# A fused layer norm, FFN, attention, FFN kernel: TensorE transposes the second tile between the pieces of the first R and runs small identity matmuls between the first tile's transposes

## The chip, the cores and the metric

The kernel runs on all 8 cores of one Trainium2 chip. Each core works on two sequences of 2048 tokens by itself; nothing is exchanged between cores. The metric is the device time in microseconds of the slowest core.

## What is computed

The layer adds three blocks to its input, one after the other. `x` is 16 sequences of 2048 tokens with 1024 features; all weights are 1024 wide.

```python
x = x + 0.5 * ffn(layernorm(x), W_r, W_k, W_v, mu_r, mu_k)
x = x + attn(layernorm(x), qkv_w, qkv_b, gate_w, gate_b, ln_g, ln_b)
x = x + 0.5 * ffn(layernorm(x), W_r, W_k, W_v, mu_r, mu_k)

# ffn: x_prev is x shifted by one token
xr, xk = mu_r*x + (1-mu_r)*x_prev, mu_k*x + (1-mu_k)*x_prev
out = sigmoid(xr @ W_r.T) * (square(relu(xk @ W_k.T)) @ W_v.T)
# attn: causal linear attention with elu+1 features and a gated k
attn = tril(q @ k.T); out = (attn @ v) / (sum(q * cumsum(k)) + 1e-6)
```

## The kernel before, in words

A core's 4096 tokens are cut into 8 tiles of 512 tokens, and the three blocks give 24 positions p: 0 to 7 are the first FFN, 8 to 15 attention, 16 to 23 the second FFN. A tile has four blocks b of 128 tokens. The order of every engine's work is written out by hand; semaphores join the engines.

The input side of an FFN tile n runs so: SyncE loads the four blocks of x (`load_x`; the table `x_home` says into which buffer, `xp`, or `xs` in a part of `RA` or `RB`), VectorE takes `v_stats`, GpSimd computes `rstd`, VectorE writes the normalized `xn` (`v_normalize`). The tile is then turned to features by tokens, `xT`: for tile 0 TensorE transposes into PSUM, and ScalarE and VectorE copy out; for all others a DMA transpose on SyncE's queue does it (`transpose_block`, semaphore `d_xT`). Mixing with the previous token is a pair for each of 16 chunks: ScalarE scales the shifted `xT` (`act_mix`), VectorE adds (`v_mixing`, semaphore `v_mix`); chunks 0 to 7 make the input of K, 8 to 15 that of R. `u32` between the two has two buffers, so the third scale waits for the first sum. `v_prep(n)` is the stats and norms of the four blocks in turn.

TensorE computes for a tile K, R and V, each 64 matmuls of 128x128 by 128x512 in 8 groups, a group in one of the eight PSUM banks; `Banks.take` hands the banks out in turn and makes TensorE wait until the bank's last user has emptied it. K's groups are emptied by ScalarE (Relu, then a square, `act_ka`), R's by ScalarE's tanh, V's by VectorE's `v_gate`; `v_residual(p, b)` adds the result to a block of x that was loaded again (`load_xr`, three buffers `xr`), and `store` writes it. ScalarE's tanh of tile 1 into `th[g]` waits for VectorE's gate of tile 0.

At the start the order on TensorE is K(0), R(0), K(1), V(0), R(1), V(1), then K, R, V of each tile from 2 on. K(0) and R(0) go chunk by chunk over eight open banks, since their weights come in four pieces each on GpSimd's queue (`w_fk`, then x of tile 1, then `w_fr`, then `w_fv` whole). On VectorE, tile p's step `v_ffn` prepares tile p+2; in positions 0 and 16 it also prepares p+1. There the order is `v_prep(p+1)`, mixing of p+1 chunks 0 to 7 (in position 0 all 16), `v_prep(p+2)`, and only then the gates of p. On SyncE's queue the DMA transposes, loads and stores stand in one order; an entry that waits holds all behind it.

Of the kernel before, what the change touches and what calls it, by code (L numbers as in the profile page):

```python
# [15 lines left out]
T = 2048  # L16
# [8 lines left out]
NXR = 3  # L25
# [25 lines left out]
class Banks:  # L51
# [47 lines left out]
def build_program():  # L99
# [108 lines left out]

    def rows(p, b):
# [65 lines left out]
    def pe_k(t, p):  # L275
        if p == NT * 2:
            t.wait_ge(d_w2["w_fk"], 16)
        t.wait_ge(v_mix, 16 * ffn_no(p) + 8)
        for jc in range(8):
            pe_wx(t, ("K", p, jc), (wf1 if p < NT else wf2)["k"], jc, xkT)  # L280

    def pe_r(t, p):
        if p == NT * 2:
            t.wait_ge(d_w2["w_fr"], 16)
        t.wait_ge(v_mix, 16 * ffn_no(p) + 16)
        for g in range(8):
            pe_xw(t, ("R", p, g), (wf1 if p < NT else wf2)["r"], g, xrT)

    def pe_v(t, p):
# [92 lines left out]
    def load_xr(sy, q):  # L382
        p, b = divmod(q, 4)
# [13 lines left out]
    def store(sy, p, b):  # L397
        q = 4 * p + b
# [13 lines left out]

    def sync_ffn(sy, p):
        m = p + 2
        if p:
            for b in range(3):
                load_xr(sy, 4 * p + b)
        if p in (0, 2 * NT):
            if p:
                for b in range(3):  # L420
                    load_x(sy, m, b)
            for b in range(4):
                transpose_block(sy, p + 1, b)
            for b in range(3 if p else 0, 4):
                load_x(sy, m, b)
# [3 lines left out]
        transposes = m < NPOS and prepared_at(m) == p  # L429
        if p == 0:  # L430
            for b in range(4):
                transpose_block(sy, m, b)
        store(sy, p, 0)
        store(sy, p, 1)
        load_xr(sy, 4 * p + 3)
        store(sy, p, 2)
        if p and transposes:
# [4 lines left out]
        else:  # L442
            last_store(sy)
# [549 lines left out]
```

## Time and profile before

| what | value |
|---|---|
| time, median of 3 runs | 1408.17 us (1406.45 to 1450.51) |
| the profiled execution's own time | 1407.29 us |
| its span, first to last instruction, slowest core | 1405.7 us |
| spans of the eight cores | 1400.0 to 1405.7 us |
| mean granted TensorE clock of the cores | 0.989 to 0.993 |
| TensorE matmul busy | 1355.4 us (96%) |
| VectorE, ScalarE, GpSimd busy | 851.7, 603.5, 118.6 us |

The profile shows the slowest core. Times in the views below are microseconds from the start of the span. A timeline row is: start, duration, engine, line, operation, output<-input, count, and in brackets the idle time before it with what ended it. "DMA to landing" is the time from a DMA's issue to its completion. In matmul rows the duration of one is its latency; in a stream they start closer together.

### The profile page before, as it was taken

Reading aid. Unit: us, or ns where it says so; the run is one execution under the profiler, and the core shown is the slowest. Engines: PE = TensorE matmul, PEld = TensorE weight load, DVE = VectorE, ACT = ScalarE, POOL = GpSimd, SP = SyncE. Lnnn points to the kernel's source line nnn. Section 1 sums busy time; section 2 is a strip of 40 time slices with the busy share of each in tenths; the row PEclk is TensorE's granted clock in tenths of the full one; section 3 lists DMA queues with packets and bytes.
Section 4 is the critical chain, followed back from the end, with each engine's and each line's share of the span. In section 5 each row is a group of like instructions: output and inputs, shape, how many; then the busy total and the mean of one; then the engine's idle time right before and its main releaser. Section 6 shows DMA issues by size and latency. Waiting matters only on the chain.

```text
span 1405.7 us, 20929 instructions; the slowest of 8 cores (1400.0 to 1405.7 us)
## 1 busy us (share of the span) xinstructions
PE 1355.4 (96%) x6608; PEld 642.7 (46%) x6608; DVE 851.7 (61%) x1468; ACT 603.5 (43%) x980; POOL 118.6 (8%) x222
## 2 busy tenths in 40 slices
PE   4599999999999999999999999999999899999998
PEld 2244444444444454454554445454454344444443
DVE  6377866776376846447137674725634886667553
ACT  4354666656341414224214232422334465665552
POOL 3111111110010100001001010100101110110000
PEclk9899999999999999999999999999999999999999
DMA  8977888765524233140140605023498275565532
GB/s 189 188 166 233 231 217 225 191 209 135 143 103 115 96 106 93 44 165 16 31 165 16 195 23 179 25 50 146 88 167 284 80 224 184 173 195 150 150 120 75
DMA packets 141899, 196.23 MB, mean 140 GB/s; under 512 B 102496, under 2 KB 102496, under 8 KB 140256
## 3 DMA queue, kind: packets, MB, share of 16 engines
q1 hardware_dynamic: 138192, 171.57, 40.2%
q0 software_dynamic: 3600, 23.33, 9.6%
q8 instruction: 55, 0.90, 0.3%
q14 instruction: 52, 0.43, 0.1%
HBM read 141.65 MB, written 50.33 MB: 137 GB/s over the span
## 4 chain that ended last, share of the span: by engine, by line
PE 88%; DVE 4%; SPq 3%; DMA 2%; ACT 2%; issue 1%; POOL 0%; DVEq 0%; ACTq 0%; POOLq 0%
PE ps L263 37%; PE ps L271 34%; PE ps L342 8%; PE ps L324 8%; SPq L394 3%; DVE bst L682 2%; DVE RC L729 1%; ACT RC L556 1%; DMA xr<-x 1%; DMA xT<-xn 1%; ACT xT L563 0%; DMA xr<-y2s 0%; POOL rstd L489 0%; DMA y1s<-xr 0%; ACT RC L591 0%
## 5 line engine op out<-in xcount | busy, mean ns | idle before, releaser
L263 PE MATMUL ps<-xT,RA 128*128 128x512 bf16 x1536 | 333.1, 379 | 0.8 <-ACT xT L563 0.8
L729 DVE SCALAR_TENSOR_TENSOR RC<-xT,cols_s,RC 128x512 bf16<-128x512 bf16 x256 | 185.1, 747 | 127.1 <-ACT RC L556 127.1
L556 ACT ACTIVATE RC<-xT,cder 128x512 f32<-128x512 bf16 x256 | 175.8, 718 | 160.9 <-DVE RC L729 141.3
L263 PEld LDWEIGHTS ps<-xT,RA 128*128 128x128 bf16 x1536 | 149.9, 98 | 182.0 <-issue 2.3
L744 DVE SCALAR_TENSOR_TENSOR RB<-RC,ps 128x512 f32<-128x512 f32 x128 | 87.3, 685 | 84.7 <-PE ps L271 72.0
L631 ACT ACTIVATE RC<-ps,cder 128x512 f32<-128x512 f32 x64 | 43.9, 687 | 213.4 <-PE ps L263 213.4
L486 POOL TENSOR_SCALAR vare<-mv 128x1 f32<-128x1 f32 x96 | 31.4, 328 | 1088.7 <-DVE mv L684 1088.7
L342 PE MATMUL ps<-RB,RC 128*128 128x342 bf16 (+2 forms) x796 | 121.3, 312 | 0.0
L263 PE MATMUL ps<-RC,RA 128*128 128x512 bf16 x512 | 114.6, 385 | 4.6 <-DVE RB L744 4.6
L324 PE MATMUL ps<-RC,RB 128*128 128x512 bf16 (+3 forms) x640 | 119.0, 347 | 0.0
L263 PE MATMUL ps<-RC,RB 128*128 128x512 bf16 x448 | 99.3, 383 | 17.9 <-DVE RC L729 17.9
L271 PE MATMUL ps<-RA,RB 128*128 128x512 bf16 x512 | 111.8, 379 | 0.0
L271 PE MATMUL ps<-RA,xT 128*128 128x512 bf16 x512 | 111.8, 379 | 0.0
L271 PE MATMUL ps<-RA,RC 128*128 128x512 bf16 x512 | 111.8, 379 | 0.0
L591 ACT ACTIVATE RC<-ps 128x512 f32<-128x512 f32 x128 | 74.8, 595 | 74.5 <-PE ps L271 74.5
L271 PE MATMUL ps<-RB,RC 128*128 128x512 bf16 x448 | 97.8, 379 | 0.0
L271 PE MATMUL ps<-RB 128*128 128x512 bf16 x448 | 97.8, 379 | 0.0
L342 PEld LDWEIGHTS ps<-RB,RC 128*128 128x128 bf16 x796 | 77.3, 97 | 42.0
L579 ACT ACTIVATE RB<-ps 128x512 f32<-128x512 f32 x120 | 71.2, 593 | 58.7 <-PE ps L263 58.5
L651 ACT CAST RC<-ps 128x512 bf16<-128x512 f32 x48 | 28.1, 585 | 154.9 <-PE ps L324 154.9
L324 PEld LDWEIGHTS ps<-RC,RB 128*128 128x128 bf16 x640 | 60.0, 98 | 58.3
L752 DVE TENSOR_TENSOR xr<-RB,xr 128x1024 f32<-128x1024 f32 x63 | 76.9, 1220 | 13.0 <-DMA xr<-x 11.1
(78 smaller groups left out, 1274.0 us busy)
## 6 DMA issues: line engine op xcount, KB each, us to landing
xr<-x SPq DMA_DIRECT2D x32, 512.0 KB, 6.4
y1s<-xr SPq DMA_DIRECT2D x32, 512.0 KB, 3.3
xr<-y1s SPq DMA_DIRECT2D x32, 512.0 KB, 6.0
y2s<-xr SPq DMA_DIRECT2D x32, 512.0 KB, 3.2
xr<-y2s SPq DMA_DIRECT2D x32, 512.0 KB, 5.4
y<-xr SPq DMA_DIRECT2D x31, 512.0 KB, 3.0
xp<-y1s SPq DMA_DIRECT2D x28, 512.0 KB, 7.7
xp<-y2s SPq DMA_DIRECT2D x16, 512.0 KB, 7.8
```

The lines of the kernel that those rows point to most:

```text
L263: op = t.matmul(out=ps[:], lhsT=w[:, cc, jc * 128:(jc + 1) * 128], rhs=act[:, cc, :], start=(cc == 0), stop=(cc == 7))
L271: op = t.matmul(out=ps[:], lhsT=act[:, cc, b * 128:(b + 1) * 128], rhs=w[:, cc, h * 512:(h + 1) * 512], start=(cc == 0), stop=(cc == 7))
L324: op = t.matmul(out=ps[:, lo:TT], lhsT=KT[:, cc, j * 128:(j + 1) * 128], rhs=qT[:, cc, lo:TT], start=(cc == 0), stop=(cc == 7))
L342: op = t.matmul(out=ps[c][:, 0:hi - lo], lhsT=aT[:, j, b * 128:(b + 1) * 128], rhs=Vb[:, j, lo:hi], start=(j == 4 * ti), stop=(j == last))
L394: sy.dma_start(out=xT[:, :, X0 + b * 128:X0 + (b + 1) * 128], in_=xn[:, b, :], transpose=True).then_inc(d_xT, 16)
L556: s.activation(out=u32[:, m % 2, :], in_=xT[:, cc, X0 - 1:X0 - 1 + TT], func=AF.Identity, scale=om[:, cc:cc + 1]).then_inc(act_u, 1)
L579: op = s.activation(out=rl32[:, jc % 2, :], in_=ps[:], func=AF.Relu)
L591: op = s.activation(out=th[:, g, :], in_=ps[:], func=AF.Tanh, scale=0.5)
L631: op = s.activation(out=ath[:, jc % 2, :], in_=ps[:], func=AF.Tanh, scale=0.5, bias=bgh[:, jc:jc + 1])
L729: v.scalar_tensor_tensor(out=dst[:, cc, :], in0=xT[:, cc, X0:X0 + TT], scalar=mu[:, cc:cc + 1], in1=u32[:, m % 2, :], op0=ALU.mult, op1=AL ...
L744: op = v.scalar_tensor_tensor(out=prod[:, g % 2, :], in0=th[:, g, :], scalar=1.0, in1=ps[:], op0=ALU.add, op1=ALU.mult)
L752: op = v.tensor_tensor(out=xr[q % NXR][:], in0=prod.rearrange("p s t -> p (s t)"), in1=xr[q % NXR][:], op=ALU.add)
```

## The change

`pe_transposes` takes a tile and a list of bank indices k. For tile 0 it is followed, after each block's eight transposes, by 20, 8, 4 and 16 matmuls of the identity with itself into bank 7, whose result is not used. Tile 1 is no longer transposed by DMA: `pe_first_r` takes six banks for R's groups 0 to 5; after chunk 3 of these it transposes tile 1's features 0 to 511 (k 0 and 1) into the other two, goes on with chunks 4 to 7, transposes features 512 to 1023 (k 2 and 3) into the same two banks, and then does R's groups 6 and 7. ScalarE and VectorE copy these out (`act_xt`, `v_xt`).

The opening of SyncE, VectorE and ScalarE is written out anew (`sync_first`, `v_first_two`, `act_first_two`). Tile 2's x is loaded as soon as the last piece of `w_fr` has landed, tile 3's after the stores of tile 0. ScalarE does its first two scales between its two copies of tile 0. Block 3 of position 0 takes its residual from the buffer its x was loaded into, so nothing is loaded again, and block 3 of position 23 gets `xp[0]`, loaded ahead (`load_last`). `x_home` and the numbering of `xr` shift to fit.

In every FFN tile, K, R and V no longer wait for all their inputs ahead: the first group waits chunk by chunk (`mixed`, `made`). In position 16, VectorE prepares tile 18 whole before it mixes tile 17, and ScalarE does tile 17's first eight scales between tanh 4 to 7 rather than after all tanh.

```diff
-    def pe_first_transposes(t):
...
+    def pe_transposes(t, n, ks=(0, 1, 2, 3), again=None):
+        psb = {k: banks.take(t, ("T", n, k), again and again[i])[:].bitcast(BF16)
+               for i, k in enumerate(ks)}
+        for b in range(4):
+            t.wait_ge(v_norm, 4 * n + b + 1)
...
+            for _ in range(0 if n else (20, 8, 4, 16)[b]):
+                t.matmul(out=banks.ps[7][:, 0:128], lhsT=idb[:], rhs=idb[:], start=True, stop=True)
...
     def pe_first_r(t):
-        ps = {}
+        ps = [banks.take(t, ("R", 0, g)) for g in range(6)]
         for cc in range(8):
             t.wait_ge(v_mix, 8 + cc + 1)
             if cc % 2 == 0:
                 t.wait_ge(d_w0["w_fr"][cc // 2], 16)
-            for g in range(8):
+            if cc == 4:
+                pe_transposes(t, 1, (0, 1))
+            for g in range(6):
...
+        pe_transposes(t, 1, (2, 3), [banks.at["T", 1, k][0] for k in (0, 1)])
+        for g in (6, 7):
+            pe_xw(t, ("R", 0, g), wf1["r"], g, xrT)
...
-        t.wait_ge(v_mix, 16 * ffn_no(p) + 8)
         for jc in range(8):
-            pe_wx(t, ("K", p, jc), (wf1 if p < NT else wf2)["k"], jc, xkT)
+            pe_wx(t, ("K", p, jc), (wf1 if p < NT else wf2)["k"], jc, xkT,
+                  mixed=None if jc else 16 * ffn_no(p))
...
+    def sync_first(sy):
+        sy.wait_ge(d_w0["w_fr"][3], 16)
+        for b in range(4):
+            load_x(sy, 2, b)
+        for b in range(4):
+            transpose_block(sy, 2, b)
+        for b in range(4):
+            store(sy, 0, b)
+        for b in range(4):
+            load_x(sy, 3, b)
...
     def act_first_two(s):
+        act_xt(s, 0, 0)
+        act_mix(s, 0, 0)
+        act_mix(s, 0, 1)
+        act_xt(s, 0, 2)
+        for i in range(2, 16):
+            act_mix(s, 0, i)
         act_first_ka(s)
-        for i in range(8):
+        act_xt(s, 1, 0)
+        for i in range(4):
             act_mix(s, 1, i)
-        for g in range(8):
+        act_tanh(s, 0, 0)
+        act_tanh(s, 0, 1)
+        act_xt(s, 1, 2)
+        for i in range(4, 8):
+            act_mix(s, 1, i)
+        for g in range(2, 8):
             act_tanh(s, 0, g)
...
-        early = mixes and prepared_at(n) < p
+        first = 2 if n < NPOS and prepared_at(n) < p else 4
...
-            if early and 2 <= g < 6:
-                act_mix(s, n, 2 * (g - 2))
-                act_mix(s, n, 2 * (g - 2) + 1)
+            if mixes and first <= g < first + 4:
+                act_mix(s, n, 2 * (g - first))
+                act_mix(s, n, 2 * (g - first) + 1)
```

On TensorE, before, the end of R(0) (`ps` from `RB,RC`) and the start of K(1) (from `RC,RB`); `bank5_free` is the wait for bank 5 to be emptied.

```order
L253 MATMUL ps2<-RB,RC 128x512
L253 MATMUL ps3<-RB,RC 128x512
L263 MATMUL ps4<-RC,RB 128x512 [waits v_mix,bank4_free]
L263 MATMUL ps4<-RC,RB 128x512 x7
L263 MATMUL ps5<-RC,RB 128x512 [waits bank5_free]
L263 MATMUL ps5<-RC,RB 128x512 x7
L263 MATMUL ps6<-RC,RB 128x512 [waits bank6_free]
```

The same place now: the last transposes of tile 1, R(0)'s groups 6 and 7, the start of K(1).

```order
L252 MATMUL ps3<-idb,xn 128x128 x2
L252 MATMUL ps2<-idb,xn 128x128 [waits v_norm]
L252 MATMUL ps2<-idb,xn 128x128
L252 MATMUL ps3<-idb,xn 128x128 x2
L306 MATMUL ps4<-RB,RC 128x512 [waits bank4_free]
L306 MATMUL ps4<-RB,RC 128x512 x7
L306 MATMUL ps5<-RB,RC 128x512 [waits bank5_free]
L306 MATMUL ps5<-RB,RC 128x512 x7
L296 MATMUL ps6<-RC,RB 128x512 [waits bank6_free,v_mix]
L296 MATMUL ps6<-RC,RB 128x512 [waits v_mix] x7
L296 MATMUL ps7<-RC,RB 128x512 [waits bank7_free]
L296 MATMUL ps7<-RC,RB 128x512 x7
```

Transposes and two whole groups of R now stand between the chunked part of R(0) and K(1); a like set of transposes stands ahead of chunk 4. R's groups 6 and 7 take banks 4 and 5 again, behind tanh 0 and 1; K(1) takes banks 6 and 7 first, behind tanh 2 and 3. Its first group waits for `v_mix` at each of its eight matmuls.

SyncE's queue from the last of the opening loads on, before (`v_y` counts residuals, `d_st0` the landed stores out of `xr0`).

```order
L470 DMA cmask<-causal_m 128x128
L394 DMA_TRANSPOSE xT<-xn 128x8x128 [waits v_carry,v_norm]
L394 DMA_TRANSPOSE xT<-xn 128x8x128 [waits v_norm] x3
L380 DMA xp0<-x 128x1024 [waits v_norm]
L380 DMA xp1<-x 128x1024
L380 DMA xp2<-x 128x1024
L380 DMA RA<-x 128x1024 [waits v_norm] x4
L380 DMA xp0<-x 128x1024 [waits v_norm]
L394 DMA_TRANSPOSE xT<-xn 128x8x128 [waits v_carry,v_norm]
L394 DMA_TRANSPOSE xT<-xn 128x8x128 [waits v_norm] x3
L403 DMA y1s<-xr0 128x1024 [waits v_y]
L403 DMA y1s<-xr1 128x1024 [waits v_y]
```

And now.

```order
L521 DMA cmask<-causal_m 128x128
L417 DMA xp1<-x 128x1024 [waits d_w_fr3]
L417 DMA xp2<-x 128x1024
L417 DMA RA<-x 128x1024 [waits v_norm] x2
L431 DMA_TRANSPOSE xT<-xn 128x8x128 [waits v_carry,v_norm]
L431 DMA_TRANSPOSE xT<-xn 128x8x128 [waits v_norm] x3
L439 DMA y1s<-xr0 128x1024 [waits v_y]
...
L439 DMA y1s<-xp0 128x1024 [waits v_y]
L417 DMA RA<-x 128x1024 [waits v_norm] x2
L417 DMA xp0<-x 128x1024 [waits d_store_0_3]
L417 DMA xp1<-x 128x1024 [waits v_norm]
L423 DMA xr0<-x 128x1024 [waits d_st0]
```

Tile 1's transposes are gone, tile 2's loads stand first, all stores of position 0 come ahead of tile 3's loads, and the third of these waits until the store out of `xp0` has landed.

VectorE in position 16, before: the last norms of tile 17 (`L693`), its mixing (`L729`), the stats and norms of tile 18, the first gate (`L744`).

```order
L693 TENSOR_SCALAR xn<-RB,mv,rstd 128x1024 [waits g_rstd] x2
L729 SCALAR_TENSOR_TENSOR RC<-xT,cols_s,RC 128x512 [waits bank5_full,act_u]
L729 SCALAR_TENSOR_TENSOR RC<-xT,cols_s,RC 128x512 [waits act_u] x7
L682 BN_STATS bst<-xp0 128x6 [waits d_xp0]
...
L682 BN_STATS bst<-RB 128x6 [waits d_xs4]
...
L693 TENSOR_SCALAR xn<-RB,mv,rstd 128x1024 [waits g_rstd]
L744 SCALAR_TENSOR_TENSOR RB<-RC,ps6 128x512 [waits bank5_full,bank6_free,bank6_full]
L729 SCALAR_TENSOR_TENSOR RC<-xT,cols_s,RC 128x512 [waits act_u]
```

And now, with the same four (`L752`, `L790`, `L741`, `L805`).

```order
L752 TENSOR_SCALAR xn<-RB,mv,rstd 128x1024 [waits g_rstd] x2
L741 BN_STATS bst<-xp0 128x6 [waits d_xp0]
...
L741 BN_STATS bst<-RB 128x6 [waits d_xs4]
...
L752 TENSOR_SCALAR xn<-RB,mv,rstd 128x1024 [waits g_rstd]
L790 SCALAR_TENSOR_TENSOR RC<-xT,cols_s,RC 128x512 [waits bank7_full,act_u]
L790 SCALAR_TENSOR_TENSOR RC<-xT,cols_s,RC 128x512 [waits act_u] x7
L805 SCALAR_TENSOR_TENSOR RB<-RC,ps0 128x512 [waits bank7_full,bank0_free,bank0_full]
L790 SCALAR_TENSOR_TENSOR RC<-xT,cols_s,RC 128x512 [waits act_u]
```

Tile 18's stats and norms have moved ahead of tile 17's mixing, and the gate comes right behind the mixing.

## Rows read from the trace of the kernel before

**Rows 1.** TensorE's timeline, the opening: start, duration, work, idle before.

```profile
15.16 1.01 PE L226 MATMUL ps<-idb,xn 128*128 128x128 bf16 x8 [2.72 <-DVE xn L693]
...
23.22 16.11 PE L238 MATMUL ps<-RC,RB 128*128 128x512 bf16 x64 [3.17 <-DVE RC L729]
...
72.46 15.39 PE L263 MATMUL ps<-RC,RB 128*128 128x512 bf16 x64 [17.91 <-DVE RC L729]
...
123.89 7.07 PE L271 MATMUL ps<-RB,RA 128*128 128x512 bf16 x32 [1.50 <-ACT RC L591]
130.79 13.98 PE L263 MATMUL ps<-RC,RB 128*128 128x512 bf16 x64
```

**Rows 2.** K(0)'s matmuls from 28.1 on, ns min/median/max, first and last start.

```profile
L238 PE MATMUL ps<-RC,RB x52: 379/379/380, 27.7 to 38.7; 128*128 128x512 bf16 x52
```

**Rows 3.** DMA: SyncE's transposes of tile 1, GpSimd's `w_fr` pieces, landings of pieces.

```profile
39.48 23.28 SPq L394 DMA_TRANSPOSE xT<-xn  x4
...
20.56 2.15 POOL L498 DMA_DIRECT2D RB<-w_fr  x4
...
DMA to landing us min/median/max: 17.4/18.8/20.2
...
DMA to landing us min/median/max: 22.5/23.9/25.4
...
DMA to landing us min/median/max: 25.4/31.0/36.7
```

**Rows 4.** ScalarE's timeline: tile 0's two copies out, tanh of tile 0.

```profile
19.55 1.93 ACT L542 COPY xT<-ps 128x1024 bf16<-128x1024 bf16 x2 [16.77 <-PE ps L226]
...
71.26 3.98 ACT L591 ACTIVATE RC<-ps 128x512 f32<-128x512 f32 x8
```

**Rows 5.** VectorE's timeline: last norm, mixing, stats, gates of the opening.

```profile
44.68 0.81 DVE L693 TENSOR_SCALAR xn<-RA,mv,rstd 128x1024 bf16<-128x1024 f32 x1 [0.85 <-POOL rstd L489]
...
75.95 1.41 DVE L729 SCALAR_TENSOR_TENSOR RC<-xT,cols_s,RC 128x512 bf16<-128x512 bf16 x2 [3.75 <-ACT RC L556]
...
82.58 1.29 DVE L682 BATCH_NORM_STATS2 bst<-xp 128x6 f32<-128x512 f32 x2
...
92.51 1.28 DVE L744 SCALAR_TENSOR_TENSOR RB<-RC,ps 128x512 f32<-128x512 f32 x2
...
95.42 1.28 DVE L744 SCALAR_TENSOR_TENSOR RB<-RC,ps 128x512 f32<-128x512 f32 x2 [0.24 <-DVE xr L752]
...
116.37 1.26 DVE L682 BATCH_NORM_STATS2 bst<-xp 128x6 f32<-128x512 f32 x2
...
121.04 1.41 DVE L729 SCALAR_TENSOR_TENSOR RC<-xT,cols_s,RC 128x512 bf16<-128x512 bf16 x2
...
127.49 0.68 DVE L744 SCALAR_TENSOR_TENSOR RB<-RC,ps 128x512 f32<-128x512 f32 x1
```

**Rows 6.** Landing of two stores at 102, of three loads of x at 63.

```profile
DMA to landing us min/median/max: 3.2/3.8/4.3
...
DMA to landing us min/median/max: 6.7/7.4/8.7
```

**Rows 7.** Position 16: TensorE's K(17); a window (PE, PEld, DVE, ACT, POOL, PEclk, DMA, GB/s).

```profile
1107.41 16.72 PE L263 MATMUL ps<-RC,RA 128*128 128x512 bf16 x64 [4.63 <-DVE RB L744]
...
1104.00:1108.00 4.00, 0.58 (x2) 0.29 (x3) 3.06 (x6) 0.00 (x0) 1.14 (x2) 0.77 0.00 0
```

**Rows 8.** Position 16: last norm of tile 17, first gate, tile 17's transposes, an `xp` load.

```profile
1077.49 0.81 DVE L693 TENSOR_SCALAR xn<-RB,mv,rstd 128x1024 bf16<-128x1024 f32 x1 [0.85 <-POOL rstd L489]
...
1106.59 0.68 DVE L744 SCALAR_TENSOR_TENSOR RB<-RC,ps 128x512 f32<-128x512 f32 x1
...
1072.33 9.65 SPq L394 DMA_TRANSPOSE xT<-xn  x4
...
DMA to landing us min/median/max: 7.7/7.7/7.7
```

**Rows 9.** VectorE's timeline, the first half of the last residual.

```profile
1400.88 0.69 DVE L762 TENSOR_TENSOR xr<-RB,xr 128x512 f32<-128x512 f32 x1 [0.81 <-DMA xr<-y2s]
```

More of the change, by code:

```diff
@@ L59, in __init__, with take @@
         self.n = 0
+        self.uses = [0] * 8
         self.at = {}
-    def take(self, t, key):
-        b, use = self.n % 8, self.n // 8
-        self.n += 1
+    def take(self, t, key, bank=None):
+        b = self.n % 8 if bank is None else bank
+        self.n += bank is None
+        use = self.uses[b]
+        self.uses[b] += 1
         self.at[key] = (b, use)
@@ L270, in pe_xw @@
         for cc in range(8):
+            if made is not None:
+                t.wait_ge(made, n + cc + 1)
             op = t.matmul(out=ps[:], lhsT=act[:, cc, b * 128:(b + 1) * 128],
@@ L397, in store @@
     def store(sy, p, b):
-        q = 4 * p + b
         if is_attn(p):
@@ L428, in sync_ffn @@
                 load_x(sy, p + 3, b)
[L429 to L432, printed above, removed]
         store(sy, p, 0)
         store(sy, p, 1)
-        load_xr(sy, 4 * p + 3)
+        if p < NPOS - 1:
+            load_xr(sy, p, 3)
         store(sy, p, 2)
-        if p and transposes:
+        if m < NPOS and prepared_at(m) == p:
             for b in range(4):
@@ L687, in v_normalize @@
         q = 4 * n + b
-        if b == 0 and n == 1:
-            banks.wait(v, ("T", 0, 3))
+        if b == 0 and n in (1, 2):
+            banks.wait(v, ("T", n - 1, 3))
         elif b == 0 and n:
-            v.wait_ge(d_xT, 64 * (n - 1))
+            xt_landed(v, n - 1)
         v.wait_ge(g_rstd, q + 1)
@@ L770, in v_ffn @@
                 v_prep(v, n, step)
+        if later:
+            for b in range(4):
+                v_stats(v, m, b)
+            for b in range(4):
+                v_normalize(v, m, b)
+        if mixes:
             banks.wait(v, ("K", p, 7))
@@ L773, in v_ffn @@
                 v_mixing(v, n, i)
-            if p == 0:
-                banks.wait(v, ("R", p, 7))
-                for i in range(8, 16):
-                    v_mixing(v, n, i)
-            for step in range(4):
-                v_prep(v, m, step)
-        else:
-            if later:
-                for b in range(4):
-                    v_stats(v, m, b)
-                for b in range(4):
-                    v_normalize(v, m, b)
-            if mixes:
-                banks.wait(v, ("K", p, 7))
-                for i in range(8):
-                    v_mixing(v, n, i)
-            elif n < NPOS:
-                v_affine(v, n)
-        if mixes and p:
+        elif n < NPOS:
+            v_affine(v, n)
+        if mixes:
             banks.wait(v, ("R", p, 7))
```

207 lines of the change are left out of this document (121 added, 86 removed).

## The prediction

> **What bounds the kernel now.** I read the shares first: TensorE's matmuls are busy 96% of the span, so only what TensorE waits for, and what runs at a low clock, can be won; about 50 us of the span lie outside its busy time. TensorE's timeline then says where. The largest hole is 17.91 us ahead of K(1), which afterwards takes 15.39 us where the same 64 matmuls take 13.98 in K(2); smaller are 2.72 and 3.17 us between and behind the first transposes, and 1.50 us inside V(1) [rows 1]. The second place is K(17) in position 16, 4.63 us of waiting and 16.72 us of work [rows 7]. The last is the tail, where half a residual waits 0.81 us for a load [rows 9]. Everything else on TensorE is a stream: 13.81 us for 64 matmuls (twice the 6.90 us from 123.89 to 130.79) [rows 1]. So the sum goes over three places, each made of a chain of VectorE, ScalarE and DMA, and the other positions count nothing.
>
> The hole ahead of K(1) is a DMA hole. SyncE issues tile 1's transposes from 39.48 and is done only 23.28 us later, while GpSimd's `w_fr` and `w_fv` are moved [rows 3]. The change takes just this transfer out.
>
> **The opening, step by step.** The identity matmuls come first. A block of eight transposes takes 1.01 us, or about 0.1 us each with its latency off; 20, 8 and 4 more take some 2.1, 0.8 and 0.4 us. The first set fits into the gap of 2.72 us, the last 16 into the 3.17 us ahead of K(0) [rows 1]. I cost them at nothing; without this cover they would be 4.9 us. What they may win is K(0)'s slow start: 16.11 us against 13.98, so 2.1 us [rows 1]. Moving ScalarE's second copy behind the first two scales wins one copy, just under 1 us [rows 4]. K(0) then runs from 22.3 to 36.2, or to 38.3 if the clock stays low. But R(0) cannot use it. The four pieces of `w_fr` land at 38.0, 41.3, 44.1 and 47.5 (issued 20.6 to 22.1, landing after 17.4, 20.2, 22.5 and 25.4) [rows 3]. Chunks 0 to 3 of six groups are 24 matmuls, 5.2 us, paced by the pieces: they end at 43.9. With K(0) slow, the six banks are emptied (six Relus of 0.5 us each behind K(0)'s last pass) only near 39.9, and chunk 3 ends at 45.1. Then TensorE needs tile 1's last norm, which VectorE ends at 45.5 [rows 5]; VectorE's order ahead of it has not changed. So both the matmuls and the copy are hidden behind `w_fr` and that norm: 0 us.
>
> The Trainium skill's page "TensorE: Matmul & The Clock Gate", in its section on the clock gate, says that half rate is the default and sustained activity lifts it, so the identity matmuls would bring K(0) to full rate. The slow K(0) of this trace agrees that it starts low. By that rule K(0) would give 2.1 us and the sum would be 2.1 us larger; by the rows of `w_fr` and of the norm it is not, and I go by these.
>
> From 45.5: four transposes, 0.4, to 45.9; 24 matmuls to 51.1; sixteen transposes, 1.3, to 52.4; R's groups 6 and 7, 3.45, to 55.8. K(1) needs bank 6, behind tanh 2 of ScalarE. ScalarE copies tile 1's first part at 46 to 47, does four scales with VectorE's sums between (a pair is 1.66 us: eight take 6.6 from 75.95 to 82.58 [rows 5]) to 50.2, two tanh at 0.5 each [rows 4], waits for the last transposes, copies to 53.4, does four more scales to 56.6 and tanh 2 to 57.2. **K(1) starts at 57.2** instead of 72.46, and at full rate.
>
> The rest of that chain sets the next wait. Five tanh to 59.7, eight mixings, 7.1, to 66.8. `v_prep(2)` takes 9.9 (82.58 to 92.51), to 76.8; tile 2's x was asked for at 47.5 and the queue is otherwise empty after `w_fv` (59.3 before, 22.6 + 36.7 [rows 3]; needed at 71.0), so it has landed. Four gate steps at 2.91 (92.51 to 95.42) end at 88.4 [rows 5]; block 3's residual needs no load now. Behind it on SyncE stand the store of block 3 and then tile 3's loads: store landed 4.3 later, 92.8; third and fourth load landed 6.7 to 8.7 after that, about 101 [rows 6]. VectorE needs 4.67 us from the last stats to the first mixing of tile 2 (116.37 to 121.04) [rows 5]: 105.5 instead of 121.04. V(1)'s fifth group follows that mixing by 2.85 (121.04 to 123.89), K(2) by 9.75 [rows 1, 5]. V(1) begins at 57.2 + 3 x 13.81 = 98.6 and wants its fifth group at 105.5; it gets it at 108.4. So a wait of 2.9 us stands there where 1.50 stood, and **K(2) starts at 115.3 instead of 130.79: 15.5 us**. Bounds: if tile 3's x comes early, TensorE alone gives 57.2 + 55.3 = 112.5, 18.3 us. If it comes 3 us late, 12.5 us, and the stall is then long enough for the clock to fall: after the 4.63 us ahead of K(17) the window 1104 to 1108 has a granted clock of 0.77, so it fell in that wait, and K(17) took 2.7 us more [rows 7]. That end is 9.8 us. From K(2) on both chains are earlier by the same amount and the stream goes on.
>
> **Position 16.** Tile 17's last norm ends at 1078.3; tile 18's fourth load goes out after the first of four transposes (1072.33 + 9.65 for all), about 1076, and lands 7.7 later, 1083.7; the last transposes land about then too [rows 8]. Plus 4.67: mixing of 17 starts at 1088.4. With tanh between it takes 6.45 (121.04 to 127.49) [rows 5], so the first gate comes at 1094.9 instead of 1106.59 [rows 8], 11.7 earlier. V(16) ends at 1102.8 (1107.41 - 4.63); K(17) then finds its bank free. It wins the wait of 4.63 and the slow start, 16.72 - 13.98 = 2.74, **7.4 us**. What is next late is R(17), at 1116.6, which needs mixing 15, 14.7 us behind the first gate as before: 1109.6. The cover is 7 us. If it were gone the gain would be 0.
>
> **The tail.** The load ahead of the last half residuals is gone; the wait of 0.81 shrinks to the 0.17 between dependent VectorE instructions: 0.6 us [rows 9]. Chunkwise waits in K, R and V count nothing: K(0) already had such waits, and its last 52 matmuls start 0.216 us apart [rows 2].
>
> **Sum.** 15.5 + 7.4 + 0.6 = 23.5 us. From the profiled execution's 1407.3 us that gives 1383.8; the median of the runs shown is 0.9 us higher, so I say 1384. That is 1.7% faster.
>
> **Rivals.** (a) Likeliest, as above, 1381 to 1387: chance 0.6. (b) Tile 3's x lands late. Its loads are now last in SyncE's queue, behind four transposes and four stores, and share the engines with them. Against it: the two loads of the pair before are out 4 us earlier. The wait in V(1) grows to 6 us and the clock falls: gain 9.8 + 7.4 + 0.6, 1389.5. Chance 0.17. (c) Everything lands early and TensorE itself bounds to K(2): 26.3 us, 1381, and with a second more from faster transposes or an earlier `w_fr` 1379 to 1380. For it: the DMA engines are freed of tile 1's transposes. Chance 0.12. (d) Position 16 wins nothing: the mixing of tile 17 is now behind tile 18's x and transposes, and decides if it ends after 1102.8, some 8 us later than I have it; then K(17) waits as before, 1391. Nothing in the rows is 8 us late. Chance 0.04. (e) Slower: a wait at each matmul of a first group keeps its weight load from running under the matmul before. The price is the latency less the pitch, 0.379 - 0.216 = 0.163 us; 46 groups with 7 more waits are 322, 52 us, 1436. It turns the change slower from 0.073 us a wait. K(0)'s rows speak against it: six such waits within 52 matmuls and no pause seen. Chance 0.04. The last 0.03 is for something unseen that takes the time anywhere. That the clock falls inside the pieces of R(0), where TensorE is half idle from 43.9 to 45.5, is part of (a): some 1.6 us, as K(1) lost before [rows 1].
>
> **How the numbers follow.** Range 1379 to 1392: it holds (a), (b), (d) and most of (c). A measurement of this kernel can tell about 2% from no change; 2% faster than the median is 1380.0. That needs (c) at its early end or a slow reference: 0.14. Slower by over 2% needs (e): 0.03. Within 2%: 0.83.
>
> **What would show it.** K(0) at full rate yet R(0) starting near 38; R(0) paused at 44 to 45.5; K(1) at about 57; a wait of some 3 us inside V(1), put down to ScalarE; K(2) at 115; no wait ahead of K(17), and the mixing of tile 17 ahead of it by several us; the last residual without a load. I am wrong if tile 3's x lands well off 101, if `v_prep(2)` waits for its x, or if TensorE's pitch in the first groups exceeds 0.216 us.

## The result and the profile after

| kernel | time, us | ratio to the kernel before, 95% interval |
|---|---|---|
| before, beside it | 1406.45 and 1408.17 | 1 |
| changed | 1392.02, median of 4 (1391.55 to 1393.29) | 0.9893 [0.9869, 0.9917] |
| forecast | 1384.0 (1379 to 1392) | |

The change makes the kernel 1.1% faster, where 1.7% was forecast; the time lies 0.02 us above the upper end of the range. By the profiled executions, the span falls from 1405.7 to 1390.0 us, 15.7 where the sum had 23.5. Runs in which the cores of a die ran at a lower clock are left out of times and ratios; on the first chip used for the experiments below the second die did so in every run, the kernel before included, so cores 0 to 3 are compared there.

TensorE's timeline of the changed kernel, slowest core (core 1), answers to [rows 1].

```profile
11.72 2.34 PE L257 MATMUL ps<-idb 128*128 128x128 bf16 x20
...
16.93 0.61 PE L252 MATMUL ps<-idb,xn 128*128 128x128 bf16 x8 [0.69 <-DVE xn L752]
...
22.81 15.53 PE L266 MATMUL ps<-RC,RB 128*128 128x512 bf16 x64 [2.71 <-DVE RC L790]
40.33 5.34 PE L281 MATMUL ps<-RB,RC 128*128 128x512 bf16 x24 [1.99 <-ACT RC L620]
45.50 1.06 PE L252 MATMUL ps<-idb,xn 128*128 128x128 bf16 x16
46.40 5.34 PE L281 MATMUL ps<-RB,RC 128*128 128x512 bf16 x24
...
57.62 13.97 PE L296 MATMUL ps<-RC,RB 128*128 128x512 bf16 x64 [1.53 <-ACT RC L642]
...
112.18 10.00 PE L306 MATMUL ps<-RB,RA 128*128 128x512 bf16 x32 [6.06 <-ACT RC L642]
122.02 13.33 PE L296 MATMUL ps<-RC,RB 128*128 128x512 bf16 x61
```

The hole of 17.91 us ahead of K(1) is gone: K(1) starts at 57.62 (forecast 57.2) and at full rate. But the wait inside V(1) is 6.06 us where 2.9 were forecast, and the second half of V(1) behind it takes 10.00 us instead of 7.07. K(2) starts at 122.02, not 115.3: 8.8 us earlier than before, not 15.5.

The granted clock says why 10.00: windows of 2 us, with the columns of [rows 7] (the eighth number is the clock).

```profile
24.00:26.00 2.00, 2.00 (x6) 0.76 (x5) 1.74 (x3) 1.71 (x3) 0.00 (x0) 0.50 1.05 166
...
108.00:110.00 2.00, 0.00 (x0) 0.00 (x0) 1.85 (x4) 0.00 (x0) 0.70 (x2) 1.00 0.99 328
110.00:112.00 2.00, 0.00 (x0) 0.00 (x0) 1.75 (x4) 1.83 (x4) 0.00 (x0) 0.83 0.98 358
112.00:114.00 2.00, 1.82 (x5) 0.74 (x6) 1.66 (x3) 2.00 (x5) 0.00 (x0) 0.50 1.18 268
...
116.00:118.00 2.00, 2.00 (x6) 0.73 (x5) 1.80 (x4) 1.66 (x3) 0.00 (x0) 0.50 0.99 195
118.00:120.00 2.00, 2.00 (x10) 0.91 (x9) 1.81 (x3) 0.95 (x2) 0.00 (x0) 0.96 0.92 233
```

The clock falls from 1.00 to 0.50 (1.2 GHz) while TensorE waits, and is back only at 118. The same 0.50 stands in K(0) at 24 to 26; the clock was 1.00 at 20 to 22 and 0.64 at 22 to 24.

Who makes V(1) wait shows in VectorE's timeline of the changed kernel, beside [rows 5].

```profile
77.07 1.28 DVE L805 SCALAR_TENSOR_TENSOR RB<-RC,ps 128x512 f32<-128x512 f32 x2
...
87.67 1.23 DVE L813 TENSOR_TENSOR xp<-RB,xp 128x1024 f32<-128x1024 f32 x1 [0.17 <-DVE RB L805]
98.08 1.29 DVE L741 BATCH_NORM_STATS2 bst<-RA 128x6 f32<-128x512 f32 x2 [9.19 <-DMA RA<-x]
...
102.73 1.28 DVE L741 BATCH_NORM_STATS2 bst<-xp 128x6 f32<-128x512 f32 x2 [1.56 <-DMA xp<-x]
104.63 1.29 DVE L741 BATCH_NORM_STATS2 bst<-xp 128x6 f32<-128x512 f32 x2 [0.30 <-DMA xp<-x]
...
109.33 1.41 DVE L790 SCALAR_TENSOR_TENSOR RC<-xT,cols_s,RC 128x512 bf16<-128x512 bf16 x2
```

The gates run from 77.07 to 88.9, as forecast (76.8 to 88.4). Then VectorE stands 9.19 us for the first block of tile 3's x and takes the last at 104.63. The first mixing of tile 2 is 4.7 us behind that, as forecast, but at 109.33 instead of 105.5. What came ahead of the last block, from the chain of waits:

```profile
88.97 8.35 DMA y1s<-xp
...
97.80 6.74 DMA xp<-x
...
104.63 1.30 DVE bst L741 x2
```

The third load waits until the store out of its buffer has landed, and that store took 8.35 us where [rows 6] had 3.2 to 4.3. The third and fourth load then took 5.3 and 6.7 us, no more than in [rows 6]; the first two, issued right behind the store, took 8.6 and 9.4. The DMA view around the four stores, with GpSimd's other transfer:

```profile
RA<-w_g POOLq DMA_DIRECT2D x1, 1024.0 KB, 11.7
...
y1s<-xr SPq DMA_DIRECT2D x3, 512.0 KB, 10.1
y1s<-xp SPq DMA_DIRECT2D x1, 512.0 KB, 8.4
...
RA<-x SPq DMA_DIRECT2D x2, 512.0 KB, 9.0
```

At 76.2 GpSimd asks for half of `w_g`, 1 MB, which lands 11.7 us later, at 87.9. The stores of position 0 now go out at 80 to 89. The first three are issued beside it (80.2, 83.1, 86.0) and take 10.1 to 10.3 us. The fourth, out of `xp`, is issued at 88.97, 1.1 us after `w_g` has landed, but in the same queue behind the other three, which land at 90.3 to 96.1.

On core 6, the core that [rows 6] come from, the stores went out at 102.2 and 102.8 before the change, just as that load (issued 91.6, 10.8 us) ended, and so they show 3.2 to 4.3. The other seven cores of the kernel before had the first store out at 92.4 to 96.0, beside `w_g`, and there it took 8.0 to 9.6 us. Core 0 of the kernel before:

```profile
L503 POOL DMA_DIRECT2D RA<-w_g x1: 1092/1092/1092, 91.5 to 91.5; - x1
...
DMA to landing us min/median/max: 11.1/11.1/11.1
...
L403 SPq DMA_DIRECT2D y1s<-xr x1: 355/355/355, 95.1 to 95.1; - x1
...
DMA to landing us min/median/max: 9.6/9.6/9.6
```

Position 16 and the tail are as forecast. TensorE's timeline beside [rows 7]:

```profile
1081.22 13.98 PE L306 MATMUL ps<-RA,RB 128*128 128x512 bf16 x64
1095.04 13.98 PE L296 MATMUL ps<-RC,RA 128*128 128x512 bf16 x64
```

VectorE's beside [rows 8, 9]:

```profile
1083.43 1.41 DVE L790 SCALAR_TENSOR_TENSOR RC<-xT,cols_s,RC 128x512 bf16<-128x512 bf16 x2
...
1089.90 0.68 DVE L805 SCALAR_TENSOR_TENSOR RB<-RC,ps 128x512 f32<-128x512 f32 x1
...
1385.12 0.69 DVE L821 TENSOR_TENSOR xp<-RB,xp 128x512 f32<-128x512 f32 x1 [0.17 <-DVE RB L805]
```

K(17) follows V(16) without a wait and takes 13.98. From K(16) to R(17) the changed kernel gains 7.5 us (1061.19 to 1123.98 before, 1053.60 to 1108.85 after), the tail 0.6.

One place was not in the sum: the first K group of tile 9, in attention.

```profile
436.68 1.02 PE L296 MATMUL ps<-xT,RA 128*128 128x512 bf16 x4 [1.19 <-DVE xT L799]
```

Before there was no wait. It costs 1.2 us. So 8.8 + 7.5 + 0.6 - 1.2 = 15.7, which is the difference of the spans.

### The profile page after: what moved, and what is told of

Same layout as the page of the kernel before. It is cut to its first block, busy times and chain, and to the rows that moved or that the text cites. A ratio compares the mean times of both kernels' runs of the same rounds, so it can differ in the third digit from the quotient of the medians.

```text
span 1390.0 us, 21441 instructions; the slowest of 8 cores (1384.9 to 1390.0 us)
## 1 busy us (share of the span) xinstructions
PE 1357.7 (98%) x6688; PEld 647.7 (47%) x6688; DVE 854.1 (61%) x1470; ACT 605.5 (44%) x982; POOL 117.9 (8%) x222
## 4 chain that ended last, share of the span: by engine, by line
PE 92%; DVE 2%; DMA 2%; issue 1%; ACT 1%; SPq 1%; POOL 0%; DVEq 0%; ACTq 0%; POOLq 0%
PE ps L296 38%; PE ps L306 36%; PE ps L377 8%; PE ps L359 8%; PE ps L266 1%; PE ps L281 1%; DVE bst L741 1%; DMA y1s<-xp 1%; DMA xT<-xn 1%; SPq L431 1%; DVE RC L790 1%; DMA xp<-x 0%; ACT RC L607 0%; DVE RB L805 0%; DMA xr<-x 0%
## 5 line engine op out<-in xcount | busy, mean ns | idle before, releaser
L790 DVE SCALAR_TENSOR_TENSOR RC<-xT,cols_s,RC 128x512 bf16<-128x512 bf16 x256 | 185.0, 747 | 96.6 <-ACT RC L607 96.6
L805 DVE SCALAR_TENSOR_TENSOR RB<-RC,ps 128x512 f32<-128x512 f32 x128 | 87.4, 685 | 91.0 <-PE ps L306 78.5
L359 PE MATMUL ps<-RC,RB 128*128 128x512 bf16 (+3 forms) x640 | 119.0, 347 | 0.0
L296 PE MATMUL ps<-RC,RA 128*128 128x512 bf16 x512 | 111.8, 379 | 0.0
L306 PE MATMUL ps<-RB,RC 128*128 128x512 bf16 x464 | 101.5, 379 | 0.0
L630 ACT ACTIVATE RB<-ps 128x512 f32<-128x512 f32 x120 | 71.3, 594 | 58.2 <-PE ps L296 58.0
L306 PEld LDWEIGHTS ps<-RA,RB 128*128 128x128 bf16 x512 | 50.1, 98 | 60.4
```

What stands on the lines that cost most here:

```text
L359: op = t.matmul(out=ps[:, lo:TT], lhsT=KT[:, cc, j * 128:(j + 1) * 128], rhs=qT[:, cc, lo:TT], start=(cc == 0), stop=(cc == 7))
L630: op = s.activation(out=rl32[:, jc % 2, :], in_=ps[:], func=AF.Relu)
L790: v.scalar_tensor_tensor(out=dst[:, cc, :], in0=xT[:, cc, X0:X0 + TT], scalar=mu[:, cc:cc + 1], in1=u32[:, m % 2, :], op0=ALU.mult, op1=AL ...
L805: op = v.scalar_tensor_tensor(out=prod[:, g % 2, :], in0=th[:, g, :], scalar=1.0, in1=ps[:], op0=ALU.add, op1=ALU.mult)
```

## The experiments

The theory after the result: tile 3's x comes late, since `w_g` makes the stores late, the one ahead of its third load among them, and the loads stand behind all stores. One rival is that the buffer shared by that store and load is all of it; another, that TensorE loses the time itself (chunkwise waits, or the slow start of K(0)). The measure is the distance from the start of K(1) to that of K(2), which is 55.25 us when nothing waits, and the wait in V(1), core by core:

| kernel | K(0), us | K(1) starts | wait in V(1) | K(1) to K(2) |
|---|---|---|---|---|
| changed, 8 cores | 13.8 to 15.8 | 56.0 to 58.0 | 3.47 to 6.06 | 60.56 to 64.40 |
| changed, another chip | 14.0 to 15.7 | 56.1 to 58.2 | 2.54 to 6.16 | 57.95 to 64.28 |
| e1_wg_late, cores 0 to 3 | 14.0 to 15.3 | 56.2 to 58.2 | 0.76 to 3.46 | 56.17 to 60.56 |
| e2_own_buffer, cores 0 to 3 | 13.8 to 15.7 | 56.3 to 59.3 | 2.28 to 4.59 | 57.69 to 61.63 |
| e3_early_x3, cores 0 to 3 | 13.8 to 15.5 | 55.8 to 58.5 | none | 55.25 |
| e4, cores 0 to 3 | 15.4 to 15.7 | 57.2 to 59.5 | none | 55.25 |
| e5_no_fill, 8 cores | 15.6 to 17.8 | 57.1 to 60.6 | 2.46 to 6.70 | 57.87 to 64.84 |
| e6_fill56, 8 cores | 13.8 to 14.0 | 55.8 to 57.2 | 3.83 to 7.06 | 60.93 to 64.61 |
| e9_whole_waits, 8 cores | 13.8 to 15.7 | 56.2 to 59.9 | 2.74 to 7.41 | 59.84 to 64.79 |
| e12_early_x3_again, 8 cores | 14.0 to 15.7 | 56.2 to 60.0 | none | 55.25 |
| e11_early_x3_fill56, 8 cores | 13.8 to 14.0 | 56.0 to 57.6 | none | 55.25 |

**e1_wg_late.** The half of `w_g` is asked for one step later.

```diff
                 i = n - 2
+                if i == 0:
+                    continue
+                if i == 1:
+                    load_w_half(g, "w_g", 0)
```

> The changed kernel, with the first half of w_g loaded with the second half at tile 3 instead of alone at tile 2. Theory 1 (the stores of position 0 land late because w_g's first half is in the queues at 76 to 88): the store out of xp0 lands 3 to 5 us after its issue at 89 instead of 8.4, tile 3's third x follows at once, the first mixing of tile 2 starts near 105.5 instead of 109.3, V(1)'s wait shrinks from 6.1 to about 3 and the clock holds; 5 to 7 us faster than the changed kernel. Theory 2 (four stores and four loads share the engines and would be slow in any case): the store lands after 7 to 8 us as before and the time moves by less than 1 us.

DMA view of e1_wg_late, core 1, 80 to 89 us; each row ends with the median us to landing.

```profile
y1s<-xr SPq DMA_DIRECT2D x2, 512.0 KB, 2.6
RA<-x SPq DMA_DIRECT2D x2, 512.0 KB, 5.7
y1s<-xp SPq DMA_DIRECT2D x1, 512.0 KB, 2.9
```

On the four cores the stores' medians are 2.6 to 2.8 us (block 3's store lands after 2.9 to 4.0), where the changed kernel's cores 0 to 3, on another chip, show medians of 6.3 to 10.1 (4.7 to 8.4). The chip is not the reason: on this one the same medians are 5.7 to 11.1 in e3, with `w_g` in its place, and 2.6 to 2.7 in e4, with `w_g` late. The mean distance K(1) to K(2) on these cores falls from 62.4 to 57.9, by 4.5 us where 5 to 7 were expected; a wait of 0.76 to 3.46 us stays, and on core 3 the second half of V(1) still takes 8.75. So `w_g` is what made the stores late. Whether it slows them directly, or slows tile 2's DMA transposes, issued on SyncE's queue right ahead of them, is not told apart. The Trainium skill says on the page "DMA: Bandwidth & Descriptors", section "Queues, rings and completion order", that each DMA engine goes round-robin over the queues that have work, packet by packet; that the same stores take two to four times as long with one more queue at work agrees with it. Spans of these cores: 1380.9 to 1386.1, against 1403.8 on average for the kernel before on this die.

**e2_own_buffer.** Tile 3's third block goes into a buffer of its own, so that its load does not wait for the store.

```diff
+    xq_s = (RA[:, 20480:22528].bitcast(F32), S("d_xq"))
...
+            elif (n, b) == (3, 2):
+                home = xq_s
```

> The changed kernel, with tile 3's block 2 in an unused piece of RA, so that no load waits for the store out of xp0; the order of SyncE's queue is the same. If the wait for the store is what makes tile 3 late: third and fourth load go out near 90.5, land near 100 to 102, mixing of tile 2 starts near 107 instead of 109.3, V(1)'s wait is 4 us; 2 us faster, 4 to 5 if the clock then holds. If the loads were slow for their own sake, the two would land at 103 to 105 as now and nothing changes.

The wait in V(1) is still 2.28 to 4.59 us. VectorE of e2_own_buffer, core 1:

```profile
98.58 1.29 DVE L744 BATCH_NORM_STATS2 bst<-RA 128x6 f32<-128x512 f32 x2 [8.03 <-DMA RA<-x]
...
104.84 1.29 DVE L744 BATCH_NORM_STATS2 bst<-xp 128x6 f32<-128x512 f32 x2 [0.87 <-DMA xp<-x]
```

Its last block comes 14.2 us behind the issue of block 3's store (90.62 to 104.84), against 15.7 in the changed kernel (88.97 to 104.63): freed of the store, the loads go out together from 91.0 on, beside the stores. The mean distance K(1) to K(2) on these cores is 59.8, against 62.4 in the changed kernel. So the shared buffer costs 2 to 3 us, as expected; it is a part, not the whole.

**e3_early_x3.** With that buffer, tile 3's first three loads stand right behind tile 2's, the fourth behind the first transpose.

```diff
         for b in range(4):
             load_x(sy, 2, b)
+        for b in range(3):
+            load_x(sy, 3, b)
         for b in range(4):
             transpose_block(sy, 2, b)
+            if b == 0:
+                load_x(sy, 3, 3)
         for b in range(4):
             store(sy, 0, b)
-        for b in range(4):
-            load_x(sy, 3, b)
```

> As e2, and three of tile 3's loads stand right behind tile 2's, the fourth behind the first transpose of tile 2. Theory: tile 3's x was the only thing late. Then the first mixing of tile 2 starts 9.2 us after VectorE's last residual of tile 0, near 98, TensorE runs from K(1) to K(2) without a wait, K(2) starts at 112.9 instead of 122.0: 9 us faster than the changed kernel, about 1383. Rival: the DMA transposes of tile 2 or its x come later behind the added loads and hold the same chain; then less than 5 us.

No wait in V(1) on any of the four cores; spans 1379.2 to 1381.6.

**e4_early_x3_wg_late.** Both edits.

> e3 with w_g's first half late as in e1. If e3 already leaves TensorE without a wait, this adds nothing (within 0.5 us). If e3 still waits for DMA, it adds what is left up to K(2) at 112.9.

The same 55.25, spans 1380.4 to 1382.7: with the x early, the late stores delay nothing that TensorE waits for.

**after_again.** The changed kernel on the second chip, for the next three: 1398.77 us, ratio 0.9879 [0.9861, 0.9897].

> The changed kernel itself, so that the variants beside it have it on the same chip. Per core, K(1) to K(2) takes 60.5 to 64.4 us against 55.25 without a wait; 15 to 16 us less than before on the cores of an undisturbed die.

**e5_no_fill.** No identity matmuls: `(0 if n else (20, 8, 4, 16)[b])` becomes `(0)`.

> The changed kernel without the 48 identity matmuls. Theory: they win nothing, since R(0) waits at chunk 4 for tile 1's last norm and for ScalarE's Relus ahead of it. K(0) takes 16.1 us instead of 15.5, R(0) starts 0.6 us later, K(1) at most 0.6 later; the time within 1 us. Rival: the matmuls keep the clock up in the opening and their loss is felt as 2 us or more.

Time 1401.6 us, ratio 0.9898 [0.9882, 0.9914], by the ratios some 2.7 us slower than after_again, with overlapping intervals; less than 1 us was expected. The core rows are firmer: K(0) takes 16.5 us on average against 15.0, and K(1) starts at 58.6 against 57.0. TensorE of e5_no_fill, its slowest core:

```profile
22.76 17.49 PE L266 MATMUL ps<-RC,RB 128*128 128x512 bf16 x64 [3.31 <-DVE RC L790]
41.92 5.34 PE L281 MATMUL ps<-RB,RC 128*128 128x512 bf16 x24 [1.66 <-ACT RC L620]
...
59.21 2.96 PE L296 MATMUL ps<-RC,RB 128*128 128x512 bf16 x13 [1.53 <-ACT RC L642]
```

R(0) starts when K(0)'s Relus have emptied the banks (`RC L620`), not when `w_fr` has landed, and with K(0) this slow its first part ends at 47.1, behind the last norm of tile 1, which ends at 44.9. K(2) is only 0.8 us later on average (119.8 against 119.0), and this kernel has no wait at tile 9, where the changed kernel has 1.2 us, so the opening alone does not account for the 2.7.

**e7_pos16_back.** Position 16 as before the change, on VectorE and ScalarE; the rest of the change stays.

```diff
-        if later:
+        if later and p != 2 * NT:
...
+            if p == 2 * NT:
+                for step in range(4):
+                    v_prep(v, m, step)
```

> The changed kernel with position 16 in the old order on VectorE (tile 18 prepared behind tile 17's mixing) and ScalarE (all tanh, then all scales). Theory: position 16 wins 7.4 us, so this is 7 to 8 us slower than the changed kernel, with 4.6 us of waiting ahead of K(17) and K(17) at 16.7 us. Rival: the gain there came from the earlier opening or from SyncE's order; then less than 3 us.

1407.37 us, ratio 0.9926 [0.99, 0.9952], by the ratios 6.6 us slower than after_again, just under the 7 to 8 expected. TensorE of e7_pos16_back, slowest core:

```profile
1106.98 16.84 PE L296 MATMUL ps<-RC,RA 128*128 128x512 bf16 x64 [4.74 <-DVE RB L805]
```

The wait of 4.63 and the slow 16.72 of [rows 7] are back.

**e10_before_pos16.** The kernel before with only VectorE's and SyncE's order in position 16 changed; ScalarE's order is that of before.

```diff
                 transpose_block(sy, p + 1, b)
+                if p and b == 0:
+                    load_x(sy, m, 3)
...
+            if p:
+                for b in range(4):
+                    v_stats(v, m, b)
+                for b in range(4):
+                    v_normalize(v, m, b)
             banks.wait(v, ("K", p, 7))
```

> The kernel before, with only position 16 changed: VectorE prepares tile 18 before it mixes tile 17, and SyncE loads tile 18's fourth block behind tile 17's first transpose; ScalarE as before. Theory: 7.4 us faster than before, no wait ahead of K(17). Rival: it needs ScalarE's scales between the tanh as well, since otherwise tile 17's mixing starts only behind tanh 7; then K(17) still waits and less than 5 us are won.

1407.94 us, ratio 0.9946 [0.9928, 0.9964], 7.7 us under the kernel before. TensorE of e10_before_pos16, slowest core:

```profile
1096.16 13.98 PE L271 MATMUL ps<-RA,RB 128*128 128x512 bf16 x64
1109.97 13.98 PE L263 MATMUL ps<-RC,RA 128*128 128x512 bf16 x64
```

So position 16 is worth its forecast 7.4 us by itself, from both sides, and ScalarE's interleaving is not needed for it.

The last four ran on a third chip. The ratios there are less sure, as the kernel before took 1407.28 to 1408.78 us five times and near 1419 twice; against the median of the five, 1407.74, they would be 0.9834 (e12), 0.9823 (e11), 0.9880 (e6) and 0.9882 (e9).

**e12_early_x3_again.** e3_early_x3 once more.

> The kernel of e3_early_x3 once more, on another chip, for its time against the kernel before. My theory (what was lost in the opening is the wait inside V(1) for tile 3's late x, and the low clock behind it, 7.3 us on an average core, 9.2 on the slowest) expects what the undisturbed cores of e3 showed: no wait in V(1) on any core, K(1) to K(2) 55.25 us on each, and some 8 to 9 us less than the changed kernel's 0.988 to 0.989 of the kernel before, so a ratio of 0.982 to 0.983. The rival (e3's cores were fast since their neighbours were disturbed and left them the DMA engines) expects waits of 1 us or more in V(1) on some cores and a ratio above 0.985.

1384.41 us, ratio 0.9807 [0.9761, 0.9852]. TensorE of e12_early_x3_again, slowest core:

```profile
40.99 7.03 PE L284 MATMUL ps<-RB,RC 128*128 128x512 bf16 x24 [1.99 <-ACT RC L625]
...
59.97 13.97 PE L299 MATMUL ps<-RC,RB 128*128 128x512 bf16 x64 [1.53 <-ACT RC L647]
...
101.40 13.98 PE L309 MATMUL ps<-RB,RA 128*128 128x512 bf16 x64
115.22 13.98 PE L299 MATMUL ps<-RC,RB 128*128 128x512 bf16 x64
```

V(1) is one piece of 13.98 on all eight cores, so e3's result is not one of four cores or one chip. K(2) starts at 112.5 on average, 119.2 in the changed kernel. Against e9_whole_waits on this chip, which is the changed kernel but for its waits, the time is 6.7 us less, under the 8 to 9 expected. About 1.2 us of that shortfall is the wait at tile 9, which e12 has and e9 has not; K(2) comes 7.6 us earlier on average than in e9 (112.5 against 120.2).

**e11_early_x3_fill56.** The same with 56 identity matmuls behind the last block of tile 0 instead of 16.

> The kernel of e12_early_x3_again with 56 identity matmuls behind the last block of tile 0 in place of 16, so that TensorE works through the 2 to 3 us ahead of K(0). They take 3.0 us at the full rate and so end about 22.5, when K(0) can start at 22.8. If the idle time ahead of K(0) is what lets the clock fall, K(0) takes 13.98 us on every core (15.5 to 17.8 were seen with 0 or 16 of them), its last pass and the Relus behind it come up to 1.6 us earlier on the cores that were slow, and K(1) by what w_fr and the last norm leave of it: 0 to 1 us of the total, ratio lower by 0 to 0.001. The rival (the clock falls or stays for another reason) expects K(0) still above 15 us on half of the cores and no gain. If the matmuls run at the low clock they end at 25 and K(0) starts 2 us late: a loss of up to 1 us.

1382.89 us, ratio 0.9803 [0.976, 0.9846]: the fastest of all, 1.8 to 2.0% under the kernel before. TensorE of e11_early_x3_fill56, slowest core:

```profile
18.41 0.61 PE L255 MATMUL ps<-idb,xn 128*128 128x128 bf16 x8 [0.83 <-DVE xn L757]
18.86 3.29 PE L260 MATMUL ps<-idb 128*128 128x128 bf16 x56
22.63 13.97 PE L269 MATMUL ps<-RC,RB 128*128 128x512 bf16 x64 [0.48 <-DVE RC L795]
```

K(0) takes 13.8 to 14.0 us on all eight cores, where 5 of 8 had 15.0 to 15.7 in e12. With that idle time filled, the clock does not fall ahead of K(0). The 1.5 us below e12 are not all won there: K(2) starts 0.5 us earlier on average (112.1 against 112.5), and the wait at tile 9 is all but gone, for a reason that stays open.

**e6_fill56.** The changed kernel with 56 for 16, nothing else.

> The changed kernel with 56 identity matmuls behind the last block in place of 16, and nothing else. K(0) 13.98 us on every core if the idle time ahead of it is the cause of the low clock. But an earlier K(1) also makes the V(1) wait for tile 3's x longer by as much, if that x is fixed by the queues, so the total moves by less than the start of K(1): 0 to 0.5 us, ratio 0.988 to 0.989. The rival (all that is won at K(1) is kept) expects 1 us or more and a ratio of 0.987.

1390.86 us, ratio 0.9854 [0.9818, 0.9889]. K(0) is 13.8 to 14.0 on all cores and K(1) starts at 56.5 on average, but the wait in V(1) is 3.83 to 7.06, and K(2) starts at 119.6, no earlier than the changed kernel's 119.2. While tile 3's x sets the end, a gain at K(1) is given back in V(1). e11 differs from e6 by the early x alone: 8.0 us.

**e9_whole_waits.** K, R and V wait once for all inputs, as before the change; of three such edits:

```diff
+        t.wait_ge(v_mix, 16 * ffn_no(p) + 8)
         for jc in range(8):
...
-                  mixed=None if jc else 16 * ffn_no(p))
+                  mixed=None)
```

> The changed kernel with the waits of K, R and V made whole again: TensorE waits once ahead of each, for all eight inputs, as before the change. My reading (a wait that is already satisfied costs nothing, and only few of the 46 first groups come before their inputs) expects the same pitch of 0.216 us in the first groups and a total within 1 us of the changed kernel: K(1) later by 0.2, where mixing 7 ends behind bank 6. Rival (e) of the prediction, that waits in a first group cost 0.163 us each, was expected to cost 52 us and would show here as a gain of that size; a gain of even 0.02 us a wait would be 6 us, ratio 0.984.

1391.13 us, ratio 0.9855 [0.9819, 0.989]: the same as e6, the variant with chunkwise waits beside it. K, R and V take 13.97 to 13.98 us with either kind of wait. TensorE of e9_whole_waits:

```profile
57.62 13.97 PE L296 MATMUL ps<-RC,RB 128*128 128x512 bf16 x64 [1.90 <-DVE RC L793]
```

K(1) waits 1.90 us instead of 1.53, on all eight cores. The chunkwise waits cost nothing that shows, and at K(1) they win 0.4 us.

## Why the prediction missed

**The step that failed** is "store landed 4.3 later, 92.8; third and fourth load landed 6.7 to 8.7 after that, about 101". The store took 8.35 us, to 97.3, and the last block was there at 104.6. The 4.3 us came from stores on core 6 that went out as `w_g` had just landed. The change brings position 0's stores forward, into the time of `w_g`, and the prediction did not look at what GpSimd's queue moves at the new time. It also took the price from one core only: on the other seven cores of the kernel before the first store already took 8.0 to 9.6 us beside `w_g`. e1 takes `w_g` away and the stores are at 2.6 to 4.0. From there the miss doubles: the wait in V(1) becomes 6.06 instead of 2.9, and the clock falls in it, so the 32 matmuls behind it take 10.00 instead of 7.07. With K(1) 0.4 us later than forecast, that is 3.2 + 2.9 + 0.4 = 6.5 of the 6.7 us by which K(2) is late. This was rival (b), with its place and its kind of price (6 us, clock falling, 1389.5), at a chance of 0.17. It counted on four stores and four loads sharing the engines and did not name `w_g`. It was held less likely because the loads ahead were out early; nothing was put against the stores themselves.

**K(1) at 57.2** held (57.62; 55.97 to 58.03 over the cores), though not for the reason given. R(0) is paced by K(0)'s Relus rather than by the pieces of `w_fr`. The prediction had this case, with chunk 3 ending at 45.1 and hidden behind the norm at 45.5; it ended at 45.5, and the norm at 45.0 (44.18 + 0.81). So there was no pause at 44 to 45.5, K(0)'s length was not hidden, and that 57.2 came out is in part luck.

**Identity matmuls at nothing**: covered, yes, but not worthless. They raise the clock (transposes at 0.61 us instead of 1.01); on six of the eight cores K(0) still took 15.3 to 15.8 behind 1.6 to 3.0 us of idle time, on the slowest 15.53 behind 2.71. Without them K(1) is 1.6 us later on average (e5), and with 56 it is 0.6 earlier (e6). The prediction bounded K(0) by 16.11 us; up to 17.8 was seen, and then the Relus end behind the norm. This far into the kernel the rate is read from the pace: the profile's clock reads 1.00 from the start on, though the first 20 identity matmuls take 2.34 us, about 0.11 us each, and the 56 of e11 3.29 us, half of that each. The pace agrees with the Trainium skill's rule on the page "TensorE: Matmul & The Clock Gate", in its part on the clock gate, as to the half rate at the start and the rise with activity.

**Position 16 at 7.4** held: 7.5 in the trace, 6.6 by e7, 7.7 by e10. The mixing of tile 17 came 2.6 us later than forecast (1083.43 against 1088.4 less the 7.6 by which K(16) is earlier), within the cover of 7.

**The tail at 0.6** and **chunkwise waits at nothing** held; rival (e) fell with e9. **Every other position at nothing** missed by the 1.2 us of tile 9.

Rival (c)'s no-wait opening exists, but needs another order on SyncE: e12 and e11 have it. They give 1384.4 and 1382.9, not 1379 to 1381. In e12 the slowest core has a later K(1) (59.97) and tile 9's wait; e11's slowest core has a span of 1380.7, 25.0 us under 1405.7, where (c) had 26.3.

## What to carry to other kernels

A transfer's duration belongs to its place: before a store or load is costed at a new time, list what every other queue moves at that time, above all weight loads asked for by another engine, and look for the same transfer on the other cores, where it may already stand at that time. Where an opening is a chain of loads, put the loads that the end waits for ahead of the stores, in buffers that no store holds; a faster engine upstream wins nothing until that is done. And where the clock falls in a stall of TensorE, count the slow matmuls behind it too (here 2.9 us behind 6.06), while a stall that nothing can shorten is a good place for cheap matmuls.

## What the runs showed of the hardware

A store of 512 KB of position 0 lands after 2.6 to 2.8 us without `w_g` (medians on cores 0 to 3 of e1) and after 6.3 to 10.1 us with this weight load of 1 MB on GpSimd's queue (medians on cores 0 to 3 of the changed kernel).

Early in a kernel the profile's clock can read 1.00 while TensorE runs at the lower level: in K(0) of e5's slowest core it reads 1.00 from 24 to 30 us, with 6 matmuls in each of the first two windows of 2 us and 11 in the third.

On core 1 of the changed kernel the granted clock fell in the wait of 6.06 us and in the 2.71 us ahead of K(0); it did not fall in the 0.48 us of e11. Behind 3.46 us in V(1) on core 3 of e1 the second half took 8.75 us, behind 2.61 us on core 0 it took 7.07. The length of the wait alone does not tell: behind 3.08 us on core 0 of e2 it took 7.07, behind 2.74 us on core 0 of e9 8.75. The clock can also be low behind a shorter wait: R(0)'s 24 matmuls took 7.03 us instead of 5.34 behind 1.99 us on core 2 of e12, and likewise on cores 2 and 5 of e11 behind a K(0) at full rate.

The wait at tile 9 (1.1 to 1.4 us) stands on all eight cores of the changed kernel and on all of e12 (up to 1.6), and on none of the kernel before, e5, e9 and e10, though the same transposes move there; e6 has 0.6 us on one core and e11 at most 0.6 on two. In the DMA view of the changed kernel, core 1, from 430.5 us to the moment when VectorE goes on (40 slices of busy tenths), the transposes' bytes end halfway:

```profile
DMA  9999999899999999999670000000100000019339
...
q8 instruction: 1, 0.02, 1.3%
```

The same stretch of e6_fill56, core 1, where VectorE hardly waits, has no packet of an instruction queue:

```profile
DMA  9999997999999999997899999999999410000000
```

In the first the consumers go on about 2.1 us behind the last of the bytes, in the second 0.7. The same stretch has no such packet in e11, e9 and e5 either, and in e12 it has one. But the kernel before has one too (cores 0, 1 and 6), likewise at the end of the transposes' bytes, and there the consumers go on some 0.6 us later. So the packet alone does not make the wait. No experiment moved it on purpose, and the cause of the wait is open.
